# Two-layer decoder: the routing and scattering of the last expert layer done inside the cross attention before it, down biases moved behind the last expert tile

**Profiler page.** The page is one execution under the profiler, slowest core; times in us unless marked ns, Lnnn a source line. Parts: engine busy times, 40 slices in busy tenths (PEclk is TensorE's granted clock), DMA queues, the critical chain, the costliest instruction groups (busy, mean ns, idle before and its releaser), DMA issues. The chain is left out here.

```text
span 1909.3 us, 36056 instructions
## 1 busy us (share of the span) xinstructions
PE 1553.4 (81%) x13338; PEld 1127.1 (59%) x13338; DVE 938.1 (49%) x2399; ACT 649.8 (34%) x1704; POOL 424.6 (22%) x480
## 2 busy tenths in 40 slices
PE   5999999996997799959952748885687359999984
PEld 3667777764664688734422633544344349999973
DVE  2656676663443356567774224654565422122217
ACT  2444444441443356624410113430355003333320
POOL 2445555543000100022110000121100271111113
PEclk9999999998998799979986779887799559999997
DMA  6681111220000300033443340010000535555532
GB/s 228 214 267 45 40 45 40 53 73 0 2 1 10 140 1 2 1 84 84 128 91 56 83 101 12 1 42 0 8 1 2 226 124 187 182 181 190 172 133 88
DMA packets 134867, 159.41 MB, mean 83 GB/s; under 512 B 55968, under 2 KB 106568, under 8 KB 133416
## 3 DMA queue, kind: packets, MB, share of 16 engines
q1 hardware_dynamic: 129112, 147.21, 25.9%
q0 software_dynamic: 3408, 9.38, 1.4%
q10 hardware_dynamic: 2176, 0.52, 0.2%
HBM read 99.13 MB, written 41.16 MB: 73 GB/s over the span
## 5 line engine op out<-in xcount | busy, mean ns | idle before, releaser
L3134 ACT ACTIVATE eb_hidden<-PS,eb_tile_bias 128x128 f32<-128x128 f32 x312 | 88.9, 368 | 224.1 <-PE PS L3373 224.1
L3373 PEld LDWEIGHTS PS<-eb_xt,eb_up 128*128 128x128 f32 x1248 | 153.3, 194 | 4.8 <-DVE eb_xt L3237 0.9
L3373 PE MATMUL PS<-eb_xt,eb_up 128*128 128x128 f32 x1248 | 153.9, 277 | 0.5 <-DVE eb_xt L3237 0.5
L3384 PE MATMUL PS<-eb_down,eb_hidden 128*128 x624 | 147.5, 380 | 0.0
L479 PE MATMUL PS<-XT,sa_wqk 128*128 128x256 f32 x512 | 130.0, 398 | 13.2 <-DMA sa_wqk<-in_sa_wqk 13.2
L330 ACT ACTIVATE sa_probs<-PS,sa_neg_max 128x128 f32<-128x128 f32 (+1 forms) x256 | 103.9, 421 | 66.5 <-DVE sa_neg_max L390 66.0
L3261 DVE TENSOR_SCALAR eb_yrow<-PS,eb_row_weight 128x256 f32<-128x256 f32 x39 | 18.9, 484 | 207.7 <-PE PS L3384 207.7
L3384 PEld LDWEIGHTS PS<-eb_down,eb_hidden 128*128 128x128 f32 x624 | 112.8, 191 | 11.9
L274 POOL TENSOR_TENSOR sa_swapped<-sa_swapped,sa_sin 128x512 f32<-128x512 f32 x64 | 87.6, 1369 | 130.2 <-DMA sa_swapped<-sa_raw 130.2
L479 PEld LDWEIGHTS PS<-XT,sa_wqk 128*128 128x128 f32 x512 | 94.2, 194 | 35.1 <-DMA sa_wqk<-in_sa_wqk 11.9
L3099 POOL DMA_INDIRECT eb_pairs<-eb_yrow,eb_row_to_i x39 | 37.4, 959 | 242.6 <-DVE eb_yrow L3261 236.0
(11 more groups left out here) (441 smaller groups left out, 3357.3 us busy)
## 6 DMA issues: line engine op xcount, KB each, us to landing
eb_up<-in_eb_up SPq DMA_DIRECT2D x39, 1024.0 KB, 5.6
eb_rows_in<-empty_rows SPq DMA_DIRECT2D x18, 1040.0 KB, 7.3
sa_swapped<-sa_raw SPq DMA_DIRECT2D x256, 64.0 KB, 2.0
mp_shifted<-mixer_v_t SPq DMA_DIRECT2D x64, 128.0 KB, 3.3
eb_down<-in_eb_down SPq DMA_DIRECT2D x8, 1024.0 KB, 14.4
eb_xrow<-eb_rows_in SPq DMA_DIRECT2D x39, 130.0 KB, 4.6
eb_pair<-eb_pairs SPq DMA_DIRECT2D x8, 512.0 KB, 4.0
ea_up<-in_ea_up SPq DMA_DIRECT2D x8, 384.0 KB, 7.7
```

Of the source, the lines that this page charges most:

```text
L3134: nc.scalar.activation(hidden[:, h % 2, m, :], half_banks(h)[:, m, :], ACT.Relu, bias=tile_bias[:, h // 2, n:n + 1])
L3373: last = mm(half_banks(h)[:, m, :], up[:, j % UB, c, (h % 2) * (HB // 2) + m, :], xt[:, j % 2, c, :], start=c == 0, stop=c == KC - 1)
L3384: last = mm(PS[:, 4 + j % 2, a * D:(a + 1) * D], hidden[:, h % 2, m, a * P:(a + 1) * P], down[:, bass.ds(e, 1), (h % 2) * (HB // 2) + m, : ...
```

**Old kernel.**

| what | value |
|---|---|
| median of three runs | 1911.23 us (1910.99 to 1912.19) |
| profiled execution, its own time | 1911.03 us |
| profiled execution, span | 1909.3 us |
| busy: PE, DVE, ACT, POOL | 1553.4, 938.1, 649.8, 424.6 us |
| TensorE clock granted, mean | 0.895 |

**Task.**

```
x = _layernorm(x + _L1_xattn_ref(x, ctx_1024, ctx_1024, mask, ...))       # 16 heads of 16, 77 keys
x = _layernorm(x + _L1_ffn_ref(x, Wr, br, W1, b1, W2, b2, gamma, beta))

def _L1_ffn_ref(tgt, Wr, br, W1, b1, W2, b2, gamma, beta):                # F = 1024, E = 8
    logits = jnp.einsum('bsd,ed->bse', tgt, Wr) + br
    top_v, top_i = jax.lax.top_k(logits, 2)
    top_w = jax.nn.softmax(top_v, axis=-1)
    router_w = jnp.sum(jax.nn.one_hot(top_i, n_exp) * top_w[..., None], axis=-2)
    h = jax.nn.relu(jnp.einsum('bsd,efd->bsef', tgt, W1) + b1)
    o = jnp.einsum('bsef,edf->bsed', h, W2) + b2
    tgt2 = jnp.einsum('bsed,bse->bsd', o, router_w)
    return _layer_norm(tgt + tgt2, gamma, beta)
```

**Change tried.** Four things move. Inside the second cross attention each batch now also gets, as soon as its rows are transposed, its logits (`route`), its choice of experts (`choose`), its ranks by a running count (`count_rows`, `place_rows`), its weights (`weigh_rows`) and its four scatters (`scatter`); the pipeline gets an iteration more. The down weights (8 MB) load at the start of that attention, into space freed by laying attention probabilities and expert buffers over scratch of the mixer. The weight transposes and down-bias products come after the last expert tile. In the tail GpSimd adds the final bias group by group, and ScalarE does the last scaling in VectorE's place.

```diff
 def units(i):
     u = [("pv", 2 * (i - 1) + x) for x in range(2)] if valid(i - 1) else []
+    u += [("rk", i - 3)] if half and valid(i - 3) else []
     u += [("q", i + 2)] if valid(i + 2) else []
...
     u += [("ot", i - 1)] if valid(i - 1) else []
+    u += [("g", i - 2)] if half and valid(i - 2) else []
     u += [("kv", i + 2)] if valid(i + 2) else []
     u += [("out", i - 1)] if valid(i - 1) else []
...
-ITERATIONS = range(-2, B + 2)
+ITERATIONS = range(-2, B + 3 if half else B + 2)
...
-               "out": out_taken, "x": xt_ready}
+               "out": out_taken, "x": xt_ready, "g": lg_taken, "rk": rank_taken}
...
 # cross attention, sync
+for e in range(E8):
+    sp.dma_start(routing.down[:, e, :, :], dram["eb_down"][:, e, :, :]).then_inc(down_in, 16)
...
 # cross attention, gpsimd, after inverse_root(i - 2)
+def scatter(b):
+    pool.wait_ge(slot_ready, b + 1)
+    pool.wait_ge(meta_ready, 4 * (b + 1))
...
+    for t in range(TB):
+        for choice in range(2):
+            nc.gpsimd.indirect_dma_start(
+                out=core.eb_rows_in[:, :],
+                out_offset=bass.IndirectOffsetOnAxis(ap=slot[:, b, t, choice:choice + 1], axis=0),
+                in_=core.XW[:, TB * b + t, :], in_offset=None).then_inc(scattered, 16)
...
 # cross attention, vector
+def choose(b):
...
+    dve.wait_ge(lg_done, b + 1)
+    nc.vector.tensor_tensor(logits[:], bank("g", b)[...], router_bias[...], ALU.add).then_inc(lg_taken, 1)
+    dve.drain()
+    for t in range(TB):
+        nc.vector.max(best[:, t, :], logits[:, t, :])
+    dve.drain()
+    for t in range(TB):
+        nc.vector.max_index(index[:, t, :], best[:, t, :], logits[:, t, :])
+    dve.drain()
+    nc.vector.tensor_copy(routing.index[:, at, :], index[:, :, 0:2])
+    nc.vector.tensor_tensor(gap[:], best[:, :, 1], best[:, :, 0], ALU.subtract).then_inc(gap_ready, 1)
+    dve.drain()
...
+def place_rows(b):
...
+def weigh_rows(b):
...
     if valid(i + 1):
         maximum(i + 1, 0)
         maximum(i + 1, 1)
+    if half and valid(i - 3):
+        place_rows(i - 3)
     if half and valid(i + 2):
         finish_q(i + 2)
     if valid(i - 1):
         normalize(i - 1)
+    if half and valid(i - 3):
+        weigh_rows(i - 3)
...
     if valid(i + 2):
         take_kv(i + 2)
+    if half and valid(i - 2):
+        choose(i - 2)
...
 # cross attention, tensor
+def route(b):
+    bank_free(("g", b))
+    pe.wait_ge(xt_ready, b + 1)
...
+def count_rows(b):
+    bank_free(("rk", b))
+    pe.wait_ge(both_ready, b + 1)
...
         outputs(2 * (i - 1) + 1)
+    if half and valid(i - 3):
+        count_rows(i - 3)
...
     if valid(i - 1):
         turn_outputs(i - 1)
+    if half and valid(i - 2) and i != B:
+        route(i - 2)
     if valid(i + 2):
         project_kv(i + 2)
     if valid(i - 1):
         project_output(i - 1)
...
 # expert block: routing, 32 scatters and the load of the down weights taken out
-for t in range(NTT):
-    for k in range(2):
-        nc.gpsimd.indirect_dma_start(out=xs[:, :], ...)
...
 # expert block, gpsimd, tail
+def add_beta(g):
+    pool.wait_ge(mixed_bias_used, g + 1)
+    for t in range(TB * g, TB * g + TB):
+        nc.gpsimd.tensor_tensor(core.X[:, t, :], core.X[:, t, :], beta[:], ALU.add).then_inc(x_beta_ready, 1)
...
 # expert block, scalar, tail
+for g in range(NTT // TB):
+    act.wait_ge(shift_step, 2 * (g + 1))
...
+    for u in range(TB):
+        nc.scalar.activation(result[:, g % 2, u, :], total[:, g * TB + u, :], ACT.Identity,
+                             scale=rstd[:, 1, g % 2, u:u + 1], bias=shift[:, g % 2, u:u + 1])
...
 # expert block, tensor: from ahead of the tiles to behind the last one
+pe.wait_ge(weight_ready, 1)
+for t in range(NTT):
...
+    last = nc.tensor.transpose(PS[0:E, 2 + t // 4 % 2, ...], weight[:, t, :], core.ident[:])
...
+for i in range(NTT // 2):
...
+        last = mm(PS[:, i % 2, u * D:(u + 1) * D], weight_t[:, t * P:(t + 1) * P], down_bias[:], start=True, stop=True)
+    last.then_inc(mixed_bias_done, 1)
+pe.wait_ge(mixed_bias_used, NTT // 2)
```

More of the change, by code:

```diff
@@ L643, in cross_attention, with probs @@
         max_t = sb("max_t", [P, 2, SEQ], BF16)
-        probs = sb("probs", [P, 2, H, SEQ])
-        raw = sb("raw", [P, 2, 2, SEQ])
+        GROUP = 4
+        if half:
+            lm, late = core.mixer.lm_all, slice(4 * SEQ, 8 * SEQ)
+            own = sb("probs", [P, 2, GROUP * SEQ])
+            groups = [[lm[:, g // 2, g % 2, late] for g in range(4)],
+                      [core.mixer.v_all[:, c, late] for c in range(KC)] + [own[:, c, :] for c in range(2)]]
+            raw = [lm[:, 1, n, 2 * SEQ:4 * SEQ].rearrange("p (u n) -> p u n", u=2) for n in range(2)]
+        else:
+            own = sb("probs", [P, 2, 4, GROUP * SEQ])
+            groups = [[own[:, n, g, :] for g in range(4)] for n in range(2)]
+            own_raw = sb("raw", [P, 2, 2, SEQ])
+            raw = [own_raw[:, n, :, :] for n in range(2)]
+        def probs(b, h):
+            return groups[b % 2][h // GROUP][0:CTX, :].rearrange("p (h n) -> p h n", h=GROUP)
         rden = sb("rden", [P, TB, H])
@@ L672, in cross_attention @@
             mask_kq = sb("mask_kq", [P, B, SEQ], BF16)
+            routing = core.routing
+            router, router_bias = sb("router", [P, KC, E8]), sb("router_bias", [P, E8])
+            iota8, token2 = sb("iota8", [P, E8]), sb("token2", [P, B * TB])
+            before32, before = sb("before32", [P, P]), sb("before", [P, P], BF16)
+            ones = sb("ones", [P, P], BF16)
+            logits, best = sb("logits", [P, TB, E8]), sb("best", [P, TB, 8])
+            index = sb("index", [P, TB, 8], mybir.dt.uint32)
+            gap, exp_gap = sb("gap", [P, TB]), sb("exp_gap", [P, TB])
+            both = sb("both", [P, 2, TB, E8], BF16)
+            rank, ranked = sb("rank", [P, TB, E8]), sb("ranked", [P, TB, 2, E8])
+            slot_f, slot = sb("slot_f", [P, TB, 2]), sb("slot", [P, B, TB, 2], I32)
         else:
@@ L781, in _ @@
                         inverse_root(i - 2)
+                    if half and valid(i - 3):
+                        scatter(i - 3)
+                if half:
+                    pool.wait_ge(scattered, 16 * 2 * TB * B)
             @block.scalar
@@ L1002, in new_x @@
                                                 ALU.subtract, ALU.mult).then_inc(x_ready, 1)
+                def choose(b):
+                    at = slice(TB * b, TB * b + TB)
+                    if b == 0:
+                        dve.wait_ge(routed_in, 32)
+                        dve.wait_ge(route_consts, 7)
+                    if b:
+                        dve.wait_ge(gap_exp_ready, b)
+                    dve.wait_ge(lg_done, b + 1)
+                    nc.vector.tensor_tensor(logits[:], bank("g", b)[:, 0:TB * E8].rearrange("p (t e) -> p t e", e=E8),
+                                            router_bias[:, :].unsqueeze(1).to_broadcast([P, TB, E8]), ALU.add)\
+                        .then_inc(lg_taken, 1)
+                    dve.drain()
[8 more added lines that the diff above has]
+                    dve.drain()
+                    nc.vector.tensor_tensor(routing.chosen[:, at, :, :].rearrange("p t k e -> p (t k) e"),
+                                            iota8[:, :].unsqueeze(1).to_broadcast([P, 2 * TB, E8]),
+                                            spread(routing.index[:, at, :].rearrange("p t k -> p (t k)"), E8),
+                                            ALU.is_equal)
+                    dve.drain()
+                    if b >= 2:
+                        dve.wait_ge(rank_done, b - 1)
+                    nc.vector.tensor_tensor(both[:, b % 2, :, :], routing.chosen[:, at, 0, :], routing.chosen[:, at, 1, :],
+                                            ALU.add).then_inc(both_ready, 1)
@@ new lines, in place_rows @@
+                def place_rows(b):
+                    at = slice(TB * b, TB * b + TB)
+                    dve.wait_ge(rank_done, b + 1)
+                    counted = bank("rk", b)
+                    nc.vector.tensor_tensor(rank[:], counted[:, 0:TB * E8].rearrange("p (t e) -> p t e", e=E8),
+                                            routing.counts.unsqueeze(1).to_broadcast([P, TB, E8]), ALU.add)
+                    dve.drain()
+                    nc.vector.tensor_tensor(routing.counts, routing.counts, counted[:, TB * E8:(TB + 1) * E8], ALU.add)\
+                        .then_inc(rank_taken, 1)
+                    nc.vector.tensor_tensor(ranked[:], routing.chosen[:, at, :, :],
+                                            rank[:, :, :].unsqueeze(2).to_broadcast([P, TB, 2, E8]), ALU.mult)
+                    dve.drain()
+                    nc.vector.tensor_reduce(slot_f[:], ranked[:], AX.X, ALU.add)
+                    dve.drain()
+                    nc.vector.scalar_tensor_tensor(slot[:, b, :, :], routing.index[:, at, :], float(B * SEQ), slot_f[:],
+                                                   ALU.mult, ALU.add).then_inc(slot_ready, 1)
```

(68 more changed lines are left out.)

248 lines of the change are left out of this document (109 added, 139 removed).

**Forecast.** The prediction took the kernel to idle on a serial chain of 81.5 us before the first expert matmul. Minus 41, plus 26 in the attention, plus 4 in the tail gave minus 11 us: 1900 us, range 1880 to 1917.

**After the run.** Change in run time: -0.67%.

| | before | after |
|---|---|---|
| median of four runs | 1911.11 us | 1896.97 us (1894.29 to 1899.2) |
| ratio, 95% interval | | 0.9933 [0.9912, 0.9954] |
| profiled execution, span | 1909.3 us | 1892.6 us |
| clock granted, mean | 0.895 | 0.900 |

The account below looks back on a forecast made before the run.

Parts of the forecast that it names:

- The first term: Between the last transposed batch and the first expert matmul: 81.5 us falls to about 40, removing 41 us.
- The second term: In the second cross attention: each batch grows by 3.2 us, 26 us in all over eight batches.
- the forecast's own case of a slower kernel: In the attention: each batch grows by 6 us, PE stands at the bank, clock falls; plus 48, 1922 us; slower 0.16.
- The step that failed: In an attention batch: 23 small instructions take 5 to 6 us of DVE's 5 spare; output projection waits for logits' bank.
- The third term: In the tail: bias work added, partly covered by PE's 7.9 us wait, scaling taken off DVE; net plus 4 us.

**Why the prediction was right in its sum and wrong in part of its reasons.**

**The main cause.** Before the change, 82.2 us lay between the last transposed batch of the attention and the first expert matmul, and nearly all of it was one serial chain: the wait for the router's loads, logits, choice, ranks, then 32 scatters 1.27 us apart. The change leaves one batch's share of it there, and the stretch fell to 38.2 us, 44.0 less. The attention grew by 27.9 us (142.7 to 170.6), the tail by 1.7. That makes 14.4 us; the measured medians differ by 14.1. (The two traces as a whole differ by 16.7 us, but 1.8 of these lie ahead of the attention, where nothing was changed, and 0.5 in the tiles.)

**The first term, 41 us off the serial stretch, held at 44.0.** Its parts were put at 10 us for the last batch's routing, 5 for four scatters, 3 and 7 for landing and entering the block, 15.5 for table and tile biases, and measured 7.1, 4.8, 10.1 and 15.7. The routing of one batch was sized too high. With routing inside the attention but all scatters put back at the entrance of the expert block, the stretch took 58.8 us and the kernel 1.0074 of the time before: routing moved alone saves 23.4 us there and costs about 28 in the attention, so it loses. It is the 28 scatters out of 32 that GpSimd now issues beside the attention, 20.6 us, at no cost to its batches (mid batches take 19.7 to 20.4 us without these scatters, 19.5 to 20.4 with them), that turn the change into a gain.

**The second term, 26 us paid in the attention, came out as 27.9, for another reason and in part by luck.** It was put at 3.2 us in each of eight batches. From one batch to the next the attention grew by 4.7 to 5.6 us three times in its middle, by 1.9 and 1.5 behind that, and by 3.1 and 5.2 at the first and the last step; that the sum is near 26 is the luck of large and small ones. The middle came near the forecast's own case of a slower kernel, 6 us in every batch and 1922 us; it did not come to that because only three of the batches and the last step grew so. The step that failed is how the batch was said to grow: VectorE with 5 us to spare in a batch, nearly filled by 23 small instructions, and the output projection standing at the PSUM bank until the logits are taken. The wait was there, 2.4 us in a batch. With the logits taken early it fell to 0.2 us, and a batch at the full granted clock still took 19.1 us, where it had been 14.7 at the same clock before. VectorE was never full: the 23 instructions took 3.3 us of it, not 5 to 6, and its busy share of a batch is 67% before and after. What counts is that a batch is one chain through TensorE, ScalarE and VectorE. The new steps stand in it at four places, ahead of the query projection (0.8 us), of the third maximum (1.0), of the key projection (0.9) and of the next mask (1.6); counted along the chain a batch's marks slip by 4.35 us. The first of the four is a PSUM bank after all, though not the one that the logits hold: the rank products take the query projection's turn, and it waits 0.53 us for the other bank. Two more runs bear the chain out. With the choice worked out twice, 1.35 us more in the chain, a batch grew by 0.6 to 1.2 us, by which trace it is compared with. With the bank freed early and the choice also moved to a place where VectorE's result is not yet wanted, the same 51 instructions made batches of 17.7 to 18.6 us instead of 19.5 to 20.4, and 17.9 instead of 19.1 where the bank was free early and the clock nearly the same.

The Trainium skill, in "VectorE: DVE Perf Modes", section "Rules for kernel authors", says of chained operations that their number is what to lower, since the pipeline drains after each in any case. The trace agrees on the number: in the second pass of the choice nine instructions on 2 to 32 numbers a row, 0.07 to 0.19 us each, took 1.35 us. It does not agree that each is followed by such a wait. Of three copies in the kernel after, the second starts 0.07 us behind the first, before that has ended, and the third, ahead of which the program itself drains the engine, 0.25 us behind the second:

```profile
1507.28 0.16 DVE L1150 COPY XW<-cb_token 128x2 f32<-128x2 f32 x1
1507.35 0.17 DVE L1151 COPY XW<-empty_rows 128x2 f32<-128x2 f32 x1
1507.60 0.17 DVE L1153 COPY XW<-empty_rows 128x2 f32<-128x2 f32 x1
```

Of the 1.35 us about 1.0 lies at the four places where the program drains the engine, 0.24 to 0.27 us from one start to the next.

**The third term, 4 us in the tail, came out as 1.7.** It was the difference of two parts, and both were sized too large: 9.7 us for the bias work behind the last tile (17.6 less the 7.9 that TensorE waits there), less 5.6 for the scaling (0.7 us in each of eight groups). With weight transposes and bias products put back ahead of the tiles, the tail was 5.7 us shorter (55.2 against 60.9). In the tail the products took 11.1 us, where they had taken 14.0 ahead of the tiles, and they fill the 7.9 us in which TensorE had waited for the first pair. The last scaling put back on VectorE made the tail 3.1 us longer. So 5.7 less 3.1 is 2.6; the other 0.9 down to 1.7 is not explained. The 0.7 us a group was right in itself (a group took 4.49 us before and takes 3.84 now), but the tail does not get all of it, since the landing of the pairs then sets the pace.

**What the biases show.** With the bias work ahead of the tiles the kernel took 1908.75 us, no different from before the change (1.0006 [0.9988, 1.0023]): that stretch grew by 16.8 us. The bias work had cost nothing while 32 scatters covered it. Moving it was not a side matter; without it the change would have been worth nothing.

**What stays open.** In the kernel after, mid batches take 19.5 to 20.4 us at a mean clock of 0.84 to 0.92 with the bank wait in them, and with the logits taken early 19.1 at 1.00 without it. So bank and clock together are worth 0.4 to 1.3 us of the 5 that a batch grew, and the chain the rest, as far as one batch at the full clock can show it; how much is bank and how much clock was not separated. Early taking did not make the kernel faster (0.9955 [0.9938, 0.9973] of before). In its one traced execution, the slowest of four, two batches fell to a clock of 0.66 and 0.68 and took 23 us; why those two did and the next one didn't is not settled, nor whether the other three executions were the same.

**What to carry to other kernels.**

Before work is moved into the idle time of a busy stage, look for where in that stage's chain it will stand: an engine that is busy for 67% takes in little if the new work stands where the rest of the chain waits for it. Here 3.3 us of small VectorE steps, with about 1.3 us of TensorE products, lengthened a batch by 4.4 us at the full clock, and by 3.1 (17.9 us for 14.8) once a part of them stood where VectorE would have waited anyway. Work on an engine outside the chain (here GpSimd's scatters) is what hides well, so it is worth pricing each half of a move by itself: here moving the routing alone lost, and the scatters, which can only move once the routing has, made the gain. And list what the removed work had covered, since that is exposed next: here 17 us of bias work.

**What the runs showed of the hardware.**

The granted clock of TensorE fell in the longer batches. In mid attention it was 1.00 throughout before the change and 0.84 to 0.92 after; these are means over a batch of the two levels, 1.2 GHz (0.50 in the rows) and 2.4 GHz. Windows of 3 us of the kernel after, around the end of a batch, and one of the run with the logits taken early. A row gives the stretch, its length, the busy time and instructions of PE, its weight loads, DVE, ACT and POOL, the granted clock, the DMA share and GB/s:

```profile
1439.00:1442.00 3.00, 0.77 (x8) 0.62 (x8) 2.23 (x11) 0.46 (x3) 1.22 (x2) 1.00 0.26 92
1442.00:1445.00 3.00, 3.00 (x19) 1.56 (x18) 2.36 (x9) 1.46 (x3) 0.00 (x0) 0.50 0.01 3
1445.00:1448.00 3.00, 2.66 (x27) 1.46 (x29) 1.96 (x5) 1.67 (x3) 0.91 (x2) 0.93 0.01 3
```

```profile
1442.00:1445.00 3.00, 3.00 (x20) 2.17 (x19) 1.88 (x7) 0.01 (x1) 0.00 (x0) 0.50 0.00 0
```

TensorE stood nearly still (busy 0.77 of 3 us, with the wait for the logits in it), and the next 3 us ran at the lower level; with TensorE busy throughout, the full clock came back in the window after. The Trainium skill, in "TensorE: Matmul & The Clock Gate", section "What's actually happening", says that the throttled level is the default and that activity releases it. The first three rows agree. The last does not show it: in that run the clock was 0.50 in all five windows from 1430 to 1445, with TensorE busy for 2.2 to 3.0 of each 3 us. How long the low level lasts was not to be foreseen: with the logits taken early, two batches in a row had a mean of 0.66 and 0.68 and the next 1.00, with 132 or 133 TensorE instructions in each, and took 23.4, 23.0 and 19.1 us. So the two batches at the lower clock were some 4 us longer.

A VectorE step that reads two arrays takes longer beside a GpSimd addition of two arrays. In the run with the scaling back on VectorE that step, twice 128 by 256 numbers, took 1.35 us the five times that an addition ran beside it and 0.88 the three times that none did. In the kernel after, where the addition mostly began 0.55 us into the step and not 0.16, it took 0.88:

```profile
1870.37 1.35 DVE L3397 SCALAR_TENSOR_TENSOR mixer_lm_all<-mixer_v_all,eb_rstd,XW 128x256 f32<-128x256 f32 x2
1870.53 1.77 POOL L3255 TENSOR_TENSOR XW<-XW,eb_beta 128x256 f32<-128x256 f32 x2
...
1889.80 0.88 DVE L3397 SCALAR_TENSOR_TENSOR mixer_lm_all<-mixer_v_all,eb_rstd,XW 128x256 f32<-128x256 f32 x2
```

In a row of 32 scatters that take 0.96 us each, one took 4.54 us in the kernel before and one 3.68 us with the scatters put back; in both cases VectorE had begun the 39 products for the tile biases, and SP the first loads of up weights, 2.6 to 4.0 us before. Neither was tried by itself.
